# Dense batch first, routed rows added into the output by the transfer

### What does this kernel compute?

```python
x = x + xattn(layernorm(x), ctx, mask)          # 16 heads, 64 keys
h = layernorm(x)
gate_probs = softmax(h @ Wg + bg)               # 8 experts
_, top_idx = top_k(gate_probs, 2)
selected = gate_probs * one_hot(top_idx).sum(-2)
selected = selected / (selected.sum(-1, keepdims=True) + 1e-08)
a = gelu(einsum('bsf,efh->bseh', h, W1) + b1)   # hidden size 512
y = einsum('bseh,ehf->bsef', a, W2) + b2
x = x + einsum('bsef,bse->bsf', y, selected)
```

### Which lines change?

The dense batch is the first instead of the last, and its eight blocks come ahead of the thirteen routed ones (`LEAD = E`). Ranking, normalizing, gating and sending of the last two batches stand between the units of the first dense blocks. The splitting of weights on GpSimd is put ahead of all sends. A row that is sent takes its row number, its own gate value and the eight sorted gate values along; the shares of the routed rows are computed from those once all slots are loaded. The rows after attention are stored to `out` beforehand, and a routed block's rows are weighted by GpSimd and added into `out` by the indirect transfer. Each block's transfers wait until those of the block before have landed. `y_slots`, its reload and the final sums are gone.

```diff
-    ROW = P + 4
+    ROW = P + 2 + E + 2
-    LEAD = 3
+    LEAD = E
...
+            for b in range(1, B):
+                t = slice(TB * b, TB * (b + 1))
+                sp.wait_ge(x1_ready, b + 1)
+                sp.dma_start(out_t[:, t, :], x1[:, t, :]).then_inc(x1_sent, 16)
             sp.wait_ge(sent, 16 * TOP * RT)
...
-            for r in range(4):
-                sp.wait_ge(y_sent[r], 32 * len(range(r, NB, 4)))
-            sp.dma_start(y_first, y_slots[0:CAP].rearrange("(t p) d -> p t d", p=P)).then_inc(ld_first, 16)
-            sp.dma_start(y_second, y_slots[CAP:2 * CAP].rearrange("(t p) d -> p t d", p=P)).then_inc(ld_second, 16)
-            for h in range(2):
-                sp.wait_ge(out_ready, h + 1)
-                sp.dma_start(out_t[:, RT // 2 * h:RT // 2 * (h + 1), :], y_out[:, RT // 2 * h:RT // 2 * (h + 1), :]).then_inc(stored, 16)
             sp.wait_ge(y_summed, TB * E)
-            sp.dma_start(out_t[:, RT:T, :], x1[:, RT:T, :]).then_inc(stored_last, 16)
-            sp.wait_ge(stored, 32)
+            sp.dma_start(out_t[:, 0:TB, :], x1[:, 0:TB, :]).then_inc(stored_last, 16)
+            sp.wait_ge(y_added, 32 * NB)
...
+            def attach(b):
+
+                t = slice(TB * b, TB * (b + 1))
+                pool.wait_ge(cand_ready, b + 1)
+                link(pool.tensor_scalar(x2n[:, routed(b), :, P + 1], cand[:, t, 1, 0:TOP], 1.0, 1.0, ALU.mult, ALU.mult))
+                link(pool.tensor_scalar(x2n[:, routed(b), :, P + 2:P + 2 + E], cand[:, t, 1, :].unsqueeze(2).to_broadcast([P, TB, TOP, E]),
+                                        1.0, 1.0, ALU.mult, ALU.mult))
...
-            for e in range(1, 4):
+            for e in range(1, 5):
                 split_weights(e)
             second_rstd(0)
-            split_weights(4)
+            split_weights(5)
+            split_weights(6)
             second_rstd(1)
+            split_weights(7)
+            second_rstd(2)
             pool.wait_ge(ids_ready, 1)
             pool.wait_ge(blanked, 16)
-            send(0)
-            second_rstd(2)
-            send(1)
+            attach(1)
+            send(1, range(1))
             second_rstd(3)
+            send(1, range(1, TB))
+            attach(2)
             send(2)
-            for e in range(5, E):
-                split_weights(e)
+            attach(3)
+            send(3)
...
             for n in range(NB):
                 pool.wait_ge(y_copied, n + 1)
+                if n == 0:
+                    pool.wait_ge(row_share, 1)
+                link(pool.tensor_tensor(y_rows[:, n % 4, :, :], y_rows[:, n % 4, :, :],
+                                        row_gate[:, 2 * n:2 * n + 2, 0:1].to_broadcast([P, 2, D]), ALU.mult))
+                if n:
+                    pool.wait_ge(y_added, 32 * n)
+                else:
+                    pool.wait_ge(x1_sent, 16 * RB)
                 for s in range(2):
-                    pool.indirect_dma_start(y_slots[:], bass.IndirectOffsetOnAxis(ap=x_in[:, n, s, P:P + 1].bitcast(U32), axis=0),
-                                            y_rows[:, n % 4, s, :], None, bounds_check=TOP * CAP - 1, oob_is_err=False).then_inc(y_sent[n % 4], 16)
-
-            pool.wait_ge(share_ready, 1)
-            pool.wait_ge(ld_first, 16)
-            def weighted(rows, k):
-
-                link(pool.tensor_tensor(rows, rows, share[:, 0:RT, k:k + 1].to_broadcast([P, RT, D]), ALU.mult))
-
-            weighted(y_first, 0)
-            link(pool.tensor_tensor(x1[:, 0:RT, :], x1[:, 0:RT, :], y_first, ALU.add))
-            pool.wait_ge(ld_second, 16)
-            weighted(y_second, 1)
-            for h in range(2):
-                t = slice(RT // 2 * h, RT // 2 * (h + 1))
-                pool.tensor_tensor(y_out[:, t, :], x1[:, t, :], y_second[:, t, :], ALU.add).then_inc(out_ready, 1)
+                    pool.indirect_dma_start(out_rows, bass.IndirectOffsetOnAxis(ap=x_in[:, n, s, P:P + 1].bitcast(U32), axis=0),
+                                            y_rows[:, n % 4, s, :], None, bounds_check=T * P - 1, oob_is_err=False,
+                                            compute_op=ALU.add).then_inc(y_added, 16)
...
@@ VectorE @@
                 if b == B - 2:
-                    places(0)
+                    dve.wait_ge(x3hi_ready, 1)
+                    dve.wait_ge(x2T_ready, 1)
+                    dve.tensor_tensor(x3_lo[:], x2T[:, 0:S], x3_hi[:].bitcast(F32), ALU.subtract).then_inc(x3lo_ready, 1)
             choose(1)
+            second_norm(2)
             normed_values(3)
             places(1)
-            second_norm(2)
+            choose(2)
             residual(3)
-            choose(2)
...
+            def row_differences():
+
+                for n in range(NB):
+                    dve.wait_ge(ld_slots[n], 16)
+                dve.tensor_tensor(row_gate[:], rows_in[:, :, P + 1:P + 2 + E], rows_in[:, :, P + 2:P + 3].to_broadcast([P, 2 * NB, 1 + E]),
+                                  ALU.subtract).then_inc(row_less, 1)
+
+            def row_shares():
+
+                dve.wait_ge(row_exp_done, 1)
+                count(dve.tensor_reduce(row_sum[:], row_gate[:, :, 1:1 + E], AX.X, ALU.add))
+                link(dve.tensor_tensor(row_norm[:], row_gate[:, :, 1], row_gate[:, :, 2], ALU.add))
+                link(dve.scalar_tensor_tensor(out=row_norm[:], in0=row_sum[:], scalar=1e-8, in1=row_norm[:], op0=ALU.mult, op1=ALU.add))
+                link(dve.reciprocal(row_norm[:], row_norm[:]))
+                dve.tensor_tensor(row_gate[:, :, 0], row_gate[:, :, 0], row_norm[:], ALU.mult).then_inc(row_share, 1)
...
             for st in range(len(STEPS)):
                 for j in (2 * st, 2 * st + 1):
                     hid_low(j)
+                    if j == 0:
+                        places(2)
+                        second_norm(3)
+                    if j == 2:
+                        choose(3)
                     if j % 2 == 0 and st >= 1:
                         bias_y(st - 1)
+                    if j == 3:
+                        count_rows()
+                        places(3)
...
+                    if j == 2 * LEAD + 4:
+                        row_differences()
+                    if j == 2 * LEAD + 6:
+                        row_shares()
...
@@ TensorE @@
             up(0)
-            table_count()
-            for j in range(1, RING):
-                up(j)
+            up(1)
+            ranks(1)
+            turn_x2(2)
+            up(2)
+            gates(2)
+            up(3)
+            project(3)
             for st in range(len(STEPS)):
                 for j in (2 * st, 2 * st + 1):
+                    if j == 0:
+                        ranks(2)
+                    if j == 1:
+                        turn_x2(3)
+                    if j == 2:
+                        gates(3)
+                    if j == 3:
+                        ranks(3)
```

More of the change, by code:

```diff
@@ L129, in build @@
         y_rows = over_v("y_rows", [P, 4, 2, D], F32, 10240)
-        x3_hi = over_v("x3_hi", [P, BS], F32R, 14336)
-        x3_lo = over_v("x3_lo", [P, BS], F32R, 15360)
+        x3_hi = sb("x3_hi", [P, BS], F32R)
+        x3_lo = sb("x3_lo", [P, BS], F32R)
         stats = sb("stats", [P, T, 6])
@@ L162, in build @@
         place = sb("place", [P, RT, TOP], U32)
[L163 to L167, removed]
+        less = sb("less", [P, TB, E])
+        gate = sb("gate", [P, TB, E])
+        gsum = sb("gsum", [P, TB])
+        norm = sb("norm", [P, TB])
+        row_gate = sb("row_gate", [P, 2 * NB, 1 + E])
+        row_sum = sb("row_sum", [P, 2 * NB])
+        row_norm = sb("row_norm", [P, 2 * NB])
+        share = sb("share", [P, TB, TOP])
         part_sel = sb("part_sel", [P, TB, TOP, E])
@@ L240, in build @@
             "gate_done", "chosen_ready", "before_ready", "rank_done", "placed"))
-        cand_less, gate_exp_done, share_ready = sem("cand_less"), sem("gate_exp_done"), sem("share_ready")
+        cand_ready, less_ready, gate_exp_done, share_ready = (sem(n) for n in ("cand_ready", "less_ready", "gate_exp_done", "share_ready"))
+        row_less, row_exp_done, row_share = sem("row_less"), sem("row_exp_done"), sem("row_share")
         ids_ready, blank_ready, blanked, sent = sem("ids_ready"), sem("blank_ready"), sem("blanked"), sem("sent")
@@ L258, in build @@
         stored_last = sem("stored_last")
-        y_sent = [sem(f"y_sent{r}") for r in range(4)]
-        ld_first, ld_second = sem("ld_first"), sem("ld_second")
-        out_ready = sem("out_ready")
+        x1_sent, y_added = sem("x1_sent"), sem("y_added")
         x_t = x.rearrange("b (t p) d -> p (b t) d", p=P)
         out_t = out.rearrange("b (t p) d -> p (b t) d", p=P)
+        out_rows = out.rearrange("b s d -> (b s) d")
         block = stack.enter_context(nc.Block())
@@ L315, in x2_bank, with routed @@
             return (6, 6, 4, 6)[b]
+        def routed(b):
+            return slice(TB * (b - 1), TB * b)
         K_ORDER = (2, 3, 0, 1)
```

(125 more changed lines are left out.)

29 lines of the change are left out of this document (13 added, 16 removed).

### What does the profiler show before the change?

How to read it: one execution, slowest core, us unless ns; L and a number is a source line. 1 busy time by engine, 2 the same in 40 slices (tenths; PEclk the granted TensorE clock), 3 DMA queues, 4 the chain that set the end, 5 groups by cost and what they waited for, 6 DMA issues and landing times.

```text
span 167.4 us, 2694 instructions
## 1 busy us (share of the span) xinstructions
PE 133.9 (80%) x835; PEld 114.8 (69%) x835; DVE 121.7 (73%) x302; ACT 90.8 (54%) x204; POOL 100.8 (60%) x131
## 2 busy tenths in 40 slices
PE   4859649997878893669995798999999999998500
PEld 3634438665756772548994797999999999998400
DVE  5698885849799989744379589888768886777600
ACT  3138728484653521104966077667777778888000
POOL 7874989999082273657996420256446565660590
PEclk9999956999999998555699699999999999999975
DMA  4505999995000010001474899401000000004104
GB/s 138 121 16 105 258 339 333 343 338 180 2 0 0 0 36 32 32 32 48 105 176 97 298 419 417 184 28 39 27 28 25 28 25 4 0 2 136 56 0 127
DMA packets 19273, 19.15 MB, mean 114 GB/s; under 512 B 1953, under 2 KB 17100, under 8 KB 18618
## 3 DMA queue, kind: packets, MB, share of 16 engines
q1 hardware_dynamic: 16834, 11.57, 24.2%
q0 software_dynamic: 2048, 7.24, 12.3%
q10 hardware_dynamic: 376, 0.16, 0.3%
HBM read 7.82 MB, written 6.42 MB: 85 GB/s over the span
## 4 chain that ended last, share of the span: by engine, by line
PE 48%; DVE 24%; POOL 10%; issue 6%; DMA 4%; ACT 4%; POOLq 1%; DVEq 0%
PE bank L1238 16%; PE bank L1252 14%; PE bank L1025 4%; DVE sumT L770 4%; DVE nmax L754 3%; PE bank L1076 3%; DMA xnT<-y_slots 3%; POOL x_slots L492 2%; DVE x_mem L693 2%; DVE k_blk L960 2%; PE bank L1036 2%; DVE nm_cols L763 2%; PE bank L1219 2%; PE bank L1207 2%; PE bank L1061 1%
## 5 line engine op out<-in xcount | busy, mean ns | idle before, releaser
L526 POOL DMA_INDIRECT y_slots<-y_rows,probs_mem x26 | 25.6, 983 | 26.0 <-DVE y_rows L947 21.4
L960 DVE TENSOR_TENSOR k_blk<-bank,k_blk 128x512 fp32r<-128x512 f32 x42 | 28.7, 684 | 8.0 <-ACT k_blk L659 8.0
L654 ACT ACTIVATE bank<-bank,bias_cols 128x256 f32<-128x256 f32 x64 | 25.9, 446 | 15.5 <-PE bank L1238 15.1
L1252 PE MATMUL bank<-k_blk,w_hl 128*128 128x256 f32 x192 | 30.5, 297 | 4.2 <-DVE k_blk L960 3.9
L1252 PEld LDWEIGHTS bank<-k_blk,w_hl 128*128 128x128 f32 x192 | 25.6, 196 | 6.7 <-issue 5.5
L659 ACT CAST k_blk<-bank 128x512 fp32r<-128x512 f32 x42 | 25.1, 601 | 0.0
L479 POOL TENSOR_TENSOR w_hl<-w_raw,w_hl 128x512 fp32r<-128x512 f32 x16 | 20.0, 1272 | 0.0
L1238 PE MATMUL bank<-x_hi,w_hl 128*128 128x256 f32 x64 | 16.7, 328 | 0.0
L492 POOL DMA_INDIRECT x_slots<-x2n,place x12 | 11.8, 987 | 7.3 <-DVE place L826 4.4
L1076 PE MATMUL bank<-probs_mem,v_blk 128*128 128x256 f32 x64 | 15.5, 383 | 0.1
L1238 PE MATMUL bank<-xT_hi,w_hl 128*128 128x256 f32 x64 | 15.2, 300 | 0.0
(11 more groups left out here) (176 smaller groups left out, 304.8 us busy)
## 6 DMA issues: line engine op xcount, KB each, us to landing
w_raw<-in_L_ffn_W SPq DMA_DIRECT2D x16, 256.0 KB, 5.8
x_slots<-blank SPq DMA_DIRECT2D x1, 3300.0 KB, 16.1
q_st<-w_hl POOLq DMA_DIRECT2D x2, 1024.0 KB, 5.6
w_dyn<-w_hl POOLq DMA_DIRECT2D x2, 1024.0 KB, 7.7
probs_mem<-x_slots SPq DMA_DIRECT2D x13, 132.0 KB, 2.4
w_last<-w_hl POOLq DMA_DIRECT2D x1, 1024.0 KB, 8.9
x_mem<-in_x SPq DMA_DIRECT2D x2, 256.0 KB, 4.1
y_slots<-y_rows,probs_mem POOLq DMA_INDIRECT x26, 2.2
```

Source lines behind the costliest of these rows:

```text
L526: pool.indirect_dma_start(y_slots[:], bass.IndirectOffsetOnAxis(ap=x_in[:, n, s, P:P + 1].bitcast(U32), axis=0), y_rows[:, n % 4, s, :], N ...
L654: act.activation(bank[j % RING][:, cols], bank[j % RING][:, cols], ACT.Gelu_apprx_tanh, bias=b1_of(st, c0 + k)).then_inc(gelu_done, 1)
L960: dve.tensor_tensor(hid_lo[:, j % RING, :], bank[j % RING][:], hid_hi[:, j % RING, :].bitcast(F32), ALU.subtract).then_inc(lo_ready, 1)
L1252: ins = pe.matmul(bank[5 - st % 2][:, 0:BS], weights_of(st, a)[:, w], h[:, j % RING, k * BS:(k + 1) * BS], start=(c0 + k == 0 and m == 0), ...
```

### What were the times without the change?

| | |
|---|---|
| median of the runs | 168.86 us |
| the profiled execution's own time | 169.31 us |
| span of the profile | 167.4 us |
| PE busy | 133.9 us (80%) |
| DVE busy | 121.7 us (73%) |
| ACT busy | 90.8 us (54%) |
| POOL busy | 100.8 us (60%) |
| the chain that ended last | PE 48%, DVE 24%, POOL 10%, issue 6%, DMA 4%, ACT 4% |

### What did the forecast say?

The serial chain of adding scatters was to be the limit: 108 + 0.7 for the multiplication + 12 x 4.1 + 1.3 + 2.6 + 1.5 for the exit = 163; predicted 162.5 us, range 155 to 171.

### What happened to the run time?

Run time went up by 21.7%.

The changed kernel takes 205.68 us (median of four runs, 204.33 to 207.78) against 168.58 us. The ratio is 1.217, 95% interval [1.205, 1.230]: it is 37 us slower. One of the four executions, the profiled one (207.78 us), is 1.7% above the fastest and is not in the ratio; the other three have a median of 205.4 us, so single times read from its trace can lie a few us late.

The account below looks back on a forecast made before the run.

Parts of the forecast that it names:

- the first routed block: On VectorE, first of the thirteen routed blocks: its rows copied out near 108 us instead of 106.71.
- the measured time: Last term of the forecast: the measured time lies 1.5 us above the span of the profile page.
- The period of the chain of scatters: GpSimd's scatters, each block waiting for the last to land: about 4.1 us per block, above TensorE's 3.5; perhaps only 3.7.
- Issue: On GpSimd, within a scatter pair: the second scatter issued 1.28 us after the first.
- Landing: Adding scatter from issue to landing in DRAM: estimated 2.6 us, against 2.1 to 2.2 for a plain one.
- Waking: GpSimd waking up after a landing, before the next issue: included in the period of about 4.1 us.
- The start of the blocks: VectorE's first subtraction of a hidden tile: near 71.5 us instead of 81.53, 10 us earlier, with the dense batch first.
- Eight dense blocks ahead: Dense blocks before the first routed one: it is copied out near 108 us, with 5 us given back for fourth-batch work.
- Shares of the routed rows: Normalizing the gates of the sent rows, between the first blocks: adds some 2 us.
- the assembly of 14 us: Scatter, reload and sums on GpSimd behind the last routed block: some 14 us, gone after the change.
- its strongest way to the other side: Adding transfer lands after 3.5 us or more, period 5 us, kernel about 175 us; slower by over 2% given 0.17.

### Why was the prediction wrong?

The prediction was 162.5 us, faster by 4%, within 155 to 171; measured were 205.7, slower by 22%. The main cause of the outcome is that all routed blocks, and GpSimd's scatters with them, now end the kernel, and that each scatter pair takes longer than a block of TensorE, 5.77 us against 3.5. Both halves were run by themselves. With the reordering and the rest of the change kept but the rows brought back by plain scatter and reload, the kernel took 187.8 us, 18.6 above the 169.2 us of the kernel before beside it; the adding scatter in place of that round trip added another 17.9. In the terms of the prediction's sum, the first routed block is 16 us late, the chain starts 3 us after it, and its twelve periods are 20 us too long: 39 of the 43 us. The rest is in small terms, among them the first and last pair and the measured time, which lies 1.9 us above the span, before and after, and not 1.5.

**The period of the chain of scatters: mis-sized, 4.1 us predicted, 5.77 measured.** The prediction saw the chain and that it would be the limit, and it named the longer landing as the risk. Three terms were too small:

- Issue. It took the 1.28 us between two plain issues. An adding scatter keeps GpSimd 1.57 us where a plain one takes 0.98, so the second issue of a pair comes 1.88 us after the first.
- Landing. It took 2.6 us; the adding transfer landed 3.1 us after its issue (median), the plain one 2.1 to 2.2. This does not hang on the shared rows: into a tensor of its own for each block it landed after 3.1 us as well.
- Waking. It allowed 0.2; the trace shows 0.83 us from the landing to the next issue.

Twelve periods make 20 us of the miss. The four combinations of wait and addition separate them: plain and unordered 179.9 us, with the wait 187.5, with the addition 195.0 (one of two executions; the other took 198.0), with both 205.7. So the addition costs more (some 15 us by itself) than the serial order (7.5 us by itself). Even without any wait, the loop of multiplication and two adding issues takes 4.87 us of GpSimd per block, above the 3.5 us of TensorE: a looser ordering would not have saved this form. That the issue grows was not in the prediction at all, as the profile before has no adding transfer.

The Trainium skill ("DMA: Bandwidth & Descriptors", "Rules for kernel authors") states that an accumulating transfer reads its destination and writes it later, with nothing that holds the bytes in between, and asks for a wait on the earlier one. No run here dropped that wait on shared rows, so no run shows a lost addition; the runs show the price of the wait, 7.5 us with plain transfers and some 10 with adding ones.

**The first routed block: 108 us predicted, 124.0 measured, and the chain starts only at 127.7.** Three steps failed:

- *The start of the blocks.* The prediction put VectorE's first hidden subtraction at 71.5, 10 us earlier; it came at 79.0 (at 77.5 to 78.4 in five other runs with the same splits). It let attention stand as it was, but the last reciprocal of attention moved from 64.28 to 72.88. The change splits one more expert's weights ahead of the first normalization, in one run of GpSimd work from 31.3 to 47.0 us, and a cast on VectorE of 128x32 numbers, which had taken 1.73 us, then took 7.41 and ended at 47.0 as the run did. In the traces of all nine kernels this cast ends 0.04 to 0.05 us after the run of splits does. With the splits spread out again it took 1.08 us, the first subtraction came at 75.0, and the kernel took 201.9 us, 3.8 less. So the held cast is about half of the miss of this step. The other half is open: even then the last reciprocal came at 69.07. One part is known: the change also cuts the subtractions of the splits into pieces half as large (32 that take 22.4 us, where 16 took 20.0), so this run of splits ended at 42.93 instead of 41.69. The Trainium skill ("SBUF — State Buffer", "SBUF: two separate sides") says that VectorE and GpSimd share a port pair under an exclusive lock held for an instruction; the trace agrees where an earlier cast, from 29.55, ended at 30.14, about as the first of two GpSimd additions did (28.84 to 31.33), but the cast of 7.41 us waited for the whole run of instructions, not for one.
- *Eight dense blocks ahead.* The prediction allowed 36.5 us from the first subtraction to the first copied rows (71.5 to 108). It was 45.0 (79.0 to 124.0). Of the 36.5 it had set aside 5 for the work of the fourth batch and 2 for the gates, so 29.5 were left for the blocks. Before, with three dense blocks ahead, the same stretch was 25.2 us (81.53 to 106.71); the prediction thus took 4.3 us for five more blocks. Moving only these five ahead in the kernel before made the stretch 39.8 us (81.51 to 121.29), 14.6 more. The 10 us that lie between are the largest single error ahead of the chain. The other 5.2 us, from 39.8 to 45.0, were less than the 7 set aside: 4.1 arise between two hidden subtractions (118.30 and 123.40, where the other kernel has 0.99 us), which is the stall under the next point, and 1.1 before it.
- *Shares of the routed rows.* Allowed for with 2 us of VectorE work. They held the first multiplication until 127.67, 3.3 us after the rows were there (124.41), and the prediction had nothing for a wait of the rows. Their exponential also takes ScalarE from its gelus for 5.1 us (116.97 to 122.04), with two table loads of 1.28 us, and TensorE waited 3.14 us. The Trainium skill ("ScalarE: Activation LUTs", "What ACT_TABLE_LOAD costs") gives 1283 ns for a load, which agrees. With the slots brought in earlier the same gap without a gelu was still there (4.5 us) and the kernel took 205.6 us, so the loads were not what held it.

**The end: the assembly of 14 us is gone, as predicted, but it was not all exposed.** Before, five dense blocks stood behind the routed ones, and TensorE ran until 158 us beside the reload. The prediction set the assembly down as a gain and no loss of that cover beside it; in its sum this is the same error as the 4.3 us for five more blocks ahead, seen from the end. Moving just these five blocks ahead of the routed ones in the kernel before, one constant, took 181.15 us against 168.7: 12.5 us slower. That is two thirds of the 18.6 us that remain without the adding scatter. The other 6 us are the rest of the change (held-up attention, shares, a multiplication in GpSimd's loop, less the earlier start); apart from the 3.8 us of the splits they were not separated by a run. The traces of the two kernels show where they arise: with the rest of the change the first scatter is issued 5.2 us later (127.7 against 122.5), the loop of GpSimd, with a multiplication in it and a period of 3.70 us, loses another 5.9 by the last scatter, and the shorter sums give back some 3.

**What held:** the chain became the limit, in the order of work that the prediction named, and its strongest way to the other side (an adding transfer that lands after 3.5 us, a period of 5 us, 175 us) pointed where the time went. It was given too small a chance and too low a price, because it asked for the landing alone to grow.

### What carries over to other kernels?

A read-modify-write chain through DRAM has to be costed per link as issue, landing and waking of the engine that issues it, and set against the spacing of the blocks that feed it. If the link is the longer one, every block behind the first adds the difference. Work whose results leave by a short way belongs behind work whose results leave by a long one: here the dense blocks covered the return of the routed rows. And work that moves into an idle stretch of GpSimd may hold up VectorE in the stage that sets the pace.

### What did the runs show of the hardware that was not expected?

- An indirect transfer with an addition keeps GpSimd 1.57 us per 128 rows of 512 bytes, a plain one 0.98; it lands 3.1 us after its issue against 2.1 to 2.2.
- A multiplication on GpSimd of 128x256 numbers is recorded with 0.62 us alone, 0.63 behind a plain issue and 1.20 right behind an adding one. It need not be slower there: its record starts some 0.55 us before the record of the adding issue ends (138.00 against 138.55) and ends 0.65 us behind it. Spans on GpSimd are rough.
- A small cast on VectorE was held for 7.41 us, to the end of a whole run of GpSimd operations (0.04 to 0.05 us behind it in all nine traces), while the larger reductions from PSUM beside it ran at their usual 0.65 us.
